# A graph-attention kernel that gets its second set of adjacency masks from memory instead of turning the first set on TensorE

## The chip, the cores and the metric

The kernel runs on one core of one Trainium2 chip. The metric is the device time of one execution in microseconds (us), the median of a few runs. Lower is better.

## The reference, cut to what matters

Eight graphs of 3000 nodes with 64 features go through a graph-attention layer with four heads and then through three graph convolutions. Both layers use the same 0/1 adjacency matrix `adj` (8 x 3000 x 3000, float32, about 0.5% ones).

```python
# layer 0, for each graph and head
scores = f_self @ f_other                       # 3000 x 3000
masked = a * scores
masked = where(masked >= 0, masked, 0.2 * masked) / 4
masked = masked + where(a == 0, -1e9, 0)
attn   = softmax(masked, axis=-1) * (a != 0)
h      = relu(attn @ feats + bias)
x      = layernorm(x + h)
# layer 1: three times H = act(A @ (H Wm^T) + H Ws^T + b), then x = layernorm(x + H)
```

## The kernel before, in words

A chunk is 500 rows of one graph's attention matrix (four tiles of 125 rows, `CT`, `P`, `C`), so a graph has six chunks (`NC`). Each chunk goes through two passes.

Pass A works on rows. A unit is one row tile, one head and 1000 columns; a chunk has 48 units (`UNITS`). TensorE makes the scores into PSUM (L458 to L460, two matmuls of 500 columns). VectorE adds the mask piece `M16` and takes the row maximum (L703, a custom instruction and the read of its accumulator). Once in twelve units four tiny VectorE instructions (L712, L716, L719, L721) make the softmax shift of a row tile, which TensorE turns (L481) and ScalarE copies (L979).

Pass B works on the turned matrix, one unit being one tile of 125 columns and two heads. TensorE makes the scores again with rows and columns exchanged (L502). VectorE applies relu and adds the turned mask `MT` (L730). TensorE adds a second product, which carries the quarter-weight part and the shift (L515). ScalarE takes the exponential into `E` (L988). For every second unit TensorE multiplies `E` by the values (L527, eight instructions in float32).

Pass B of a chunk runs beside pass A of the next. Every engine has its own instruction list, written out step by step. In step r of a body, TensorE does `exponent_b` of unit r-7, `scores_a` of unit r, `values_b` where due, a turn where due, and `scores_b` of unit r-5 (L532 to L550); VectorE does `maximum_a` of unit r and then `relu_b` of unit r-5 (L757 to L773); ScalarE does its due copy and then the exponential of unit r-6 (L991). A graph therefore has these stages:

- a steady stage, `body(b, 1)` to `body(b, 5)`, 240 steps with both passes;
- pass B alone, `body(b, 6)` and a few steps more, 48 units, with three PSUM places in rotation; the nodes are centred on VectorE meanwhile (L808);
- the convolutions (L622 on, matmuls at L645), with the projections of the next graph and all 48 units of pass A of its chunk 0 put between the matmuls, two units every 12 slots (L604 to L610).

The adjacency is read once, in pieces of one row tile by 1000 columns (488 KB, twelve per chunk, `PIECES`). SyncE issues the load of piece p into `A32` (two buffers) as soon as the mask of piece p-2 is made (L357). GpSimd makes the mask in bfloat16, 0 or -2^35, into `M16` (three buffers, L1112), once the maximum of piece p-3 is done. TensorE turns each mask piece with eight 125 x 125 transposes (L475 to L477; the plan at L67 puts piece p at step 4p+1), and ScalarE copies the result from PSUM into `MT`, which holds two whole chunks (L976). From `MT` GpSimd makes the 8-bit adjacency `AT` for the convolutions, 125 x 3000 at a time (L1119). The rest of `MT` serves as work space for the convolutions (`M3`, `SQUARES`, `WL`, L175 to L200). The scores of a pass-B unit wait until the whole exponential of the unit that held the place before is done (L495, L499), and the exponential waits for both matmuls of `exponent_b`.

## Time and profile before

| | us |
|---|---|
| median of 3 runs (lowest, highest) | 7182.49 (7179.69, 7187.9) |
| the profiled execution's own time | 7177.85 |
| span of the profiled execution, first to last instruction | 7175.8 |
| TensorE matmuls busy in it | 6538.0 (91%) |
| VectorE busy | 5922.1 (83%) |
| ScalarE busy | 3176.1 (44%) |
| GpSimd busy | 1201.2 (17%) |

One execution is profiled. PE is TensorE's matmuls, PEld its weight loads, DVE VectorE, ACT ScalarE, POOL GpSimd, SPq the DMA queue of SyncE. The mean granted TensorE clock is 0.983 of full speed. Busy shares are averages over stages with different limits, so the stages have to be read one by one; the times below are us from the start of the span, and graph 0 has its steady stage at about 150 to 705, pass B alone at 707 to 804, the convolutions at 812 to 1025. The pattern repeats for the other seven graphs, except that the last has no next graph to prepare.

### The profile page before, as it was taken

To read this page: it belongs to the slowest core of one execution; us is meant where nothing else is said; L and a number is where in the kernel's file an instruction comes from. 1 tells how busy PE (TensorE), PEld (TensorE's weight loads), DVE (VectorE), ACT (ScalarE), POOL (GpSimd) and SP (SyncE) were. 2 spreads that over 40 slices of the span, in tenths; PEclk is the share of its full clock that TensorE was granted. 3 is DMA by queue.
4 is the path that set the end of the run, shared out by engine and by line. 5 is a ranking of instruction groups with operands and counts; after the bars stand their busy time and mean duration, and the time that the engine had idled before them with its cause. 6 is when DMAs were issued, how large, how long until landed. Compare 5 with 4: busy or idle time off the path is not lost.

```text
span 7175.8 us, 102028 instructions
## 1 busy us (share of the span) xinstructions
PE 6538.0 (91%) x40566; PEld 2930.4 (41%) x40566; DVE 5922.1 (83%) x8885; ACT 3176.1 (44%) x3538; POOL 1201.2 (17%) x823
## 2 busy tenths in 40 slices
PE   6999999999999999999999999999999999999989
PEld 3333443334433344333443334433344333443334
DVE  6999569994799947999489994899948999389981
ACT  2555325553255533555235552355523555145550
POOL 1221022210222102221022210222102221022200
PEclk8999999999999999999999999999999999999999
DMA  3111121111211122110211102111021110211100
GB/s 92 55 59 46 25 73 55 60 43 34 70 58 59 35 45 64 56 62 29 53 60 56 60 29 55 60 57 59 25 61 55 61 62 18 64 61 58 61 12 5
DMA packets 196181, 368.57 MB, mean 51 GB/s; under 512 B 83771, under 2 KB 120635, under 8 KB 195707
## 3 DMA queue, kind: packets, MB, share of 16 engines
q1 hardware_dynamic: 195706, 362.05, 16.7%
q8 instruction: 322, 5.28, 0.3%
q14 instruction: 153, 1.25, 0.1%
HBM read 337.43 MB, written 24.58 MB: 50 GB/s over the span
## 4 chain that ended last, share of the span: by engine, by line
PE 60%; DVE 25%; ACT 11%; issue 2%; DMA 1%; SPq 0%; POOL 0%; DVEq 0%; ACTq 0%; POOLq 0%
PE pB L645 16%; PE pB L502 11%; DVE pA L703 11%; PE pO L527 11%; ACT E L988 11%; DVE pB L730 10%; PE pB L515 8%; PE pA L459 6%; PE pB L459 1%; PE pB L649 1%; PE pO L563 1%; PE misc L477 1%; PE misc L437 1%; DMA A<-in_adj 1%; DVE cm L703 1%
## 5 line engine op out<-in xcount | busy, mean ns | idle before, releaser
L988 ACT ACTIVATE E<-pB 125x1000 f32<-125x1000 f32 x2168 | 2170.0, 1004 | 2192.6 <-PE pB L515 2192.4
L730 DVE SCALAR_TENSOR_TENSOR pB<-pB,MT 125x1000 f32<-125x1000 f32 x2168 | 2645.2, 1220 | 127.0 <-PE pB L502 123.0
L703 DVE CUSTOM_DVE_ANT_0 pA<-pA,M 125x1000 f32<-125x1000 f32 x2088 | 2501.0, 1198 | 284.8 <-PE pA L459 234.6
L502 PE MATMUL pB<-FS,FO 96*125 96x500 bf16 x4336 | 1386.8, 402 | 375.2 <-ACT E L988 373.2
L459 PE MATMUL pA<-FO,FS 96*125 96x500 bf16 x4176 | 1313.5, 396 | 107.7 <-DVE cm L703 73.9
L1112 POOL TENSOR_SCALAR M<-A 125x1000 bf16<-125x1000 f32 x576 | 591.2, 1026 | 4449.4 <-DVE cm L703 2149.3
L515 PE MATMUL pB<-FQ,FO 98*125 98x500 bf16 x4336 | 1292.0, 379 | 0.5 <-DVE pB L730 0.2
L645 PE MATMUL pB<-AT,MT 125*64 125x500 fp8e4 x10368 | 1186.2, 377 | 37.7 <-DVE MT L878 37.6
L527 PE MATMUL pO<-E,VA 125*17 125x500 f32 x9216 | 1193.3, 590 | 4.8 <-ACT E L988 4.8
L502 PEld LDWEIGHTS pB<-FS,FO 96*125 96x125 bf16 x4336 | 432.0, 136 | 1434.2 <-ACT E L988 1373.9
L976 ACT COPY MT<-misc 125x1000 bf16<-125x1000 bf16 x576 | 574.1, 997 | 521.6 <-PE misc L477 521.3
L645 PEld LDWEIGHTS pB<-AT,MT 125*64 125x64 bf16 x10368 | 552.7, 110 | 602.3 <-issue 163.2
L515 PEld LDWEIGHTS pB<-FQ,FO 98*125 98x125 bf16 x4336 | 584.2, 138 | 445.4 <-issue 115.9
L459 PEld LDWEIGHTS pA<-FO,FS 96*125 96x125 bf16 x4176 | 459.9, 137 | 712.3 <-DVE cm L703 505.3
L1119 POOL TENSOR_SCALAR AT<-MT 125x3000 uint8<-125x3000 bf16 x192 | 519.9, 2708 | 1238.5 <-ACT MT L976 1235.4
L873 DVE TENSOR_TENSOR OT<-pO,MT 125x512 f32<-125x512 f32 x72 | 49.8, 692 | 519.1 <-ACT MT L1025 519.1
L477 PEld LDWEIGHTS misc<-ident,M 125*125 125x125 bf16 x4608 | 368.7, 141 | 96.2 <-issue 8.3
L477 PE MATMUL misc<-ident,M 125*125 125x125 bf16 x4608 | 370.0, 225 | 2.7 <-POOL M L1112 2.7
L527 PEld LDWEIGHTS pO<-E,VA 125*17 125x17 f32 x9216 | 152.7, 95 | 445.6 <-issue 417.4
L703 DVE DVE_READ_ACCUMULATOR2_ANT cm<- 125x1 f32 x2304 | 325.3, 141 | 0.0
L703 DVE CUSTOM_DVE_ANT_0 pB<-pB,M 125x1000 f32<-125x1000 f32 x216 | 266.1, 1232 | 0.0
L1062 ACT ACTIVATE HT<-pB,bcol 128x500 f32<-128x500 f32 x72 | 48.8, 678 | 324.8 <-PE pB L645 324.8
(90 smaller groups left out, 2520.5 us busy)
## 6 DMA issues: line engine op xcount, KB each, us to landing
A<-in_adj SPq DMA_DIRECT2D x576, 488.3 KB
scratch<-E SPq DMA_DIRECT2D x48, 375.0 KB, 2.7
FO<-scratch SPq DMA_DIRECT2D x48, 375.0 KB, 12.1
FS<-scratch SPq DMA_DIRECT2D x288, 62.5 KB, 4.2
E<-in_x SPq DMA_DIRECT2D x48, 125.0 KB
X<-in_x SPq DMA_DIRECT2D x16, 375.0 KB
out<-H SPq DMA_DIRECT2D x8, 750.0 KB
MT<-in_L_gnn_Ws SPq DMA_DIRECT2D x6, 16.0 KB
```

What stands on the lines that cost most here:

```text
L459: last = mm(bank_a(k, u)[0:P, a, 0:C], FS[:, slot(k, 3), h, P * t:P * t + P], FO[0:KS, h, PIECE * j + C * a:PIECE * j + C * a + C], start= ...
L477: last = nc.tensor.transpose(misc16[0:P, s, 0:P], M16[:, i % 3, P * s:P * s + P], id16)
L502: last = mm(bank_b(k, u)[0:P, a, 0:C], FO[0:KS, h, P * i:P * i + P], FS[:, slot(k, 3), h, :], start=True, stop=True)
L515: last = mm(bank_b(k, u)[0:P, a, 0:C], FO[0:KX, h, P * i:P * i + P], FQ[:, slot(k, 2), h, :], start=False, stop=True, skip_group_check=True)
L527: last = mm(pO[32 * h:32 * h + V, 0:C], VA[:, i, h, :], E[0:P, (2 * i + h // 2) % 4, C * (h % 2):C * (h % 2) + C], start=(i == 0), stop=(i ...
L645: last = mm(bank[F * h:F * h + F, 0:C], M3[:, l % 2, t, a, :], AT[:, tile, N // 2 * h + C * j:N // 2 * h + C * j + C].bitcast(FP8), start= ...
L703: v.tensor_tensor_reduce(pu, pu, banks(M16[:, p % 3, :]), 1.0, NEG, ALU.add, ALU.max, cm[:, p // NJ % 2, h, p % NJ:p % NJ + 1]).then_inc(m ...
L730: v.scalar_tensor_tensor(out=pu, in0=pu, scalar=0.0, op0=ALU.max, in1=MT[:, slot(k, 2), i, :].unsqueeze(1).broadcast_to([P, 2, C]), op1=AL ...
L976: cp(MT[:, slot(c, 2), BPP * j:BPP * j + BPP, P * t:P * t + P], misc16[0:P, :, 0:P]).then_inc(placed[kind], 1)
L988: nc.scalar.activation(banks(E[0:P, u % 4, :]), bank_b(k, u)[0:P, :, 0:C], ACT.Exp, scale=0.2).then_inc(exp_done, 1)
L1112: g.tensor_scalar(M16[:, p % 3, :], A32[:, p % 2, :], -1.0, BIG, ALU.add, ALU.mult).then_inc(m16_ready, 1)
L1119: g.tensor_scalar(AT[:, :, q:q + P], MT[:, slot(k, 2), :, P * t:P * t + P], ONE8 / BIG, ONE8, ALU.mult, ALU.add).then_inc(at_done, 1)
```

## The change

The host lays out a second copy of the adjacency, turned and cut by chunk, `in_adj_turned`, of the same size and type as `adj`. SyncE loads it in pieces of two column tiles by 500 rows (488 KB) into `AT32`, alternating with the loads of the rows. Each adjacency load is now two DMAs, of 112 and of 13 partitions. GpSimd makes the turned mask from `AT32` into `MT`, a ring of four pieces, and `AT` from the same `AT32`. TensorE's mask transposes and ScalarE's mask copies are gone. The exponential of a unit is two instructions of 500 columns, each released by its own matmul, and each half of the next scores waits for its own half of the exponential. `M3`, `SQUARES` and `WL` lie in a buffer of their own, `M3S`.

```diff
+ROWS = (slice(0, 112), slice(112, P))
...
-    plan = [(4 * p + 1, "mask", p, 0) for p in range(PIECES)]
+    plan = []
...
-        MT = sb("MT", [P, 2, T, C], BF16)
+        MT = sb("MT", [P, RING, 2, C], BF16)
+        AT32 = sb("AT32", [P, 2, 2, C], F32)
+        M3S = sb("M3S", [P, 2 * T * 3 * F], BF16)
...
-            def load_rows(b, run, k):
-                for p in range(PIECES):
-                    if k == 1 and p == 3 and b >= 1:
-                        store_result(b - 1)
-                    sp.wait_ge(m16_ready, upto(run, k, PIECES, p + 1))
+            def load_rows(b, run, k, p):
+                sp.wait_ge(m16_ready, upto(run, k, PIECES, p + 1))
+                apart(sp)
+                for rows in ROWS:
+                    sp.dma_start(A32[rows, p % 2, :], adj_v[b, first_tile(k) + p // NJ, p % NJ, rows, :]
+                                 ).then_inc(a_in[p % 2], 16)
+            def load_turned(b, k, q):
+                e = k * PIECES + q
+                if b * NC * PIECES + e >= 2:
+                    sp.wait_ge(at_done, b * (NC * PIECES) + e - 1)
                     apart(sp)
-                    sp.dma_start(A32[:, p % 2, :], adj_v[b, first_tile(k) + p // NJ, p % NJ]
-                                 ).then_inc(a_in[p % 2], 16)
+                for rows in ROWS:
+                    sp.dma_start(AT32[rows, q % 2, :, :], adjt[b, k, rows, 2 * q:2 * q + 2, :]
+                                 ).then_inc(t_in[q % 2], 16)
...
-                load_rows(b, b, 1)
-                load_queries(2, 2)
-                for k in range(2, NC - 1):
-                    load_rows(b, b, k)
-                    sp.wait_ge(sm_full, upto(b, k - 1, UNITS, 0))
-                    apart(sp)
-                    load_queries(k + 1, (k + 1) % 3)
-                sp.wait_ge(y_out, (b + 1) * 16)
-                apart(sp)
-                for h in range(2):
-                    sp.dma_start(X1_by_tile[:, h, :, :], x_v[b, :, HALF * h:HALF * h + HALF, :]).then_inc(x_res, 16)
-                load_rows(b, b, NC - 1)
-                sp.wait_ge(sx_full, (b + 1) * (NC * UNITS))
+                for k in range(1, NC):
+                    for p in range(PIECES):
+                        if k == 1 and p == 3 and b >= 1:
+                            store_result(b - 1)
+                        load_rows(b, b, k, p)
+                        load_turned(b, k - 1, p)
+                    if k == 1:
+                        load_queries(2, 2)
+                    elif k + 1 < NC:
+                        sp.wait_ge(sm_full, upto(b, k - 1, UNITS, 0))
+                        apart(sp)
+                        load_queries(k + 1, (k + 1) % 3)
+                    if k == NC - 2:
+                        sp.wait_ge(y_out, (b + 1) * 16)
+                        apart(sp)
+                        for h in range(2):
+                            sp.dma_start(X1_by_tile[:, h, :, :], x_v[b, :, HALF * h:HALF * h + HALF, :]
+                                         ).then_inc(x_res, 16)
+                for p in range(PIECES):
+                    load_turned(b, NC - 1, p)
...
-                if kind == "mask":
-                    pe.wait_ge(m16_ready, upto(b, k, PIECES, i + 3))
-                    for s in range(BPP):
-                        last = nc.tensor.transpose(misc16[0:P, s, 0:P], M16[:, i % 3, P * s:P * s + P], id16)
...
-                if place < 2:
-                    pe.wait_ge(exp_done, upto_b(b, k, UNITS, u + 1))
-                elif place == 2:
+                if place == 2:
                     pe.wait_ge(max_done, upto(b, NC, UNITS, 1))
-                else:
-                    pe.wait_ge(exp_done, upto_b(b, k, UNITS, u))
                 for a in range(2):
                     h = 2 * pair + a
+                    if place < 2:
+                        pe.wait_ge(exp_done, upto_b(b, k, 2 * UNITS, 2 * u + 1 + a))
+                    elif place > 2:
+                        pe.wait_ge(exp_done, upto_b(b, k, 2 * UNITS, 2 * u - 1 + a))
...
-                    last = mm(bank_b(k, u)[0:P, a, 0:C], FO[0:KX, h, P * i:P * i + P], FQ[:, slot(k, 2), h, :],
-                              start=False, stop=True, skip_group_check=True)
-                last.then_inc(sx_full, 1)
+                    mm(bank_b(k, u)[0:P, a, 0:C], FO[0:KX, h, P * i:P * i + P], FQ[:, slot(k, 2), h, :],
+                       start=False, stop=True, skip_group_check=True).then_inc(sx_full, 1)
...
-                if u == 0:
-                    dve.wait_ge(placed["mask"], nth(b, k, "mask", PIECES - 1))
+                e = u // 4
+                if u % 4 == 0:
+                    dve.wait_ge(mt_ready, upto(b, k, PIECES, e + 1))
                 dve.wait_ge(sm_full, upto(b, k, UNITS, u + 1))
-                i = u // PAIRS
                 pu = bank_b(k, u)[0:P, :, 0:C]
                 v.scalar_tensor_tensor(out=pu, in0=pu, scalar=0.0, op0=ALU.max,
-                                       in1=MT[:, slot(k, 2), i, :].unsqueeze(1).broadcast_to([P, 2, C]),
+                                       in1=MT[:, e % RING, u // PAIRS % 2, :].unsqueeze(1).broadcast_to([P, 2, C]),
...
-                if kind == "mask":
-                    t, j = i // NJ, i % NJ
-                    cp(MT[:, slot(c, 2), BPP * j:BPP * j + BPP, P * t:P * t + P], misc16[0:P, :, 0:P]
-                       ).then_inc(placed[kind], 1)
...
-                act.wait_ge(sx_full, upto(b, k, UNITS, u + 1))
-                if u >= 4 or not (isinstance(k, int) and k == 0):
+                if u >= 4 or k >= 1:
                     act.wait_ge(pv_done, upto(b, k, T, u // 2 - 1))
-                nc.scalar.activation(banks(E[0:P, u % 4, :]), bank_b(k, u)[0:P, :, 0:C], ACT.Exp, scale=0.2
-                                     ).then_inc(exp_done, 1)
+                for a in range(2):
+                    act.wait_ge(sx_full, upto(b, k, 2 * UNITS, 2 * u + a + 1))
+                    nc.scalar.activation(E[0:P, u % 4, C * a:C * a + C], bank_b(k, u)[0:P, a, 0:C], ACT.Exp, scale=0.2
+                                         ).then_inc(exp_done, 1)
...
-                    pool.wait_ge(turned["mask"], nth(b, k, "mask", p - 3))
...
-            def adjacency8(b, k, t):
-                pool.wait_ge(placed["mask"], nth(b, k, "mask", NJ * t + NJ - 1))
-                q = C * k + P * t
+            def mask_turned(b, k, q):
+                e = b * (NC * PIECES) + k * PIECES + q
+                pool.wait_ge(t_in[q % 2], upto(b, k, 16 * PIECES, (q // 2 + 1) * 32))
+                if e >= RING:
+                    pool.wait_ge(relu_done, (e - RING + 1) * 4)
                 apart(pool)
-                g.tensor_scalar(AT[:, :, q:q + P], MT[:, slot(k, 2), :, P * t:P * t + P], ONE8 / BIG, ONE8,
+                g.tensor_scalar(MT[:, q % RING, :, :], AT32[:, q % 2, :, :], -1.0, BIG, ALU.add, ALU.mult
+                                ).then_inc(mt_ready, 1)
+            def adjacency8(b, k, q):
+                if k == 0 and q == 0 and b >= 1:
+                    pool.wait_ge(acc_full, b * (LAYERS * GROUPS))
+                    apart(pool)
+                g.tensor_scalar(AT[:, 2 * q:2 * q + 2, C * k:C * k + C], AT32[:, q % 2, :, :], ONE8, 0.0,
                                 ALU.mult, ALU.add).then_inc(at_done, 1)
-            def chunk(b, k):
+            def first_masks(b):
                 for p in range(PIECES):
-                    if k >= 1 and p % NJ == NJ - 1 and p >= 2 * NJ - 1:
-                        adjacency8(b, k, p // NJ - 1)
-                    mask(b, k, p)
+                    mask(b, 0, p)
                     if p == 4:
-                        quarter(b, k)
-                    if k == 1 and 3 <= p < 3 + CT:
-                        if p == 3 and b >= 1:
-                            pool.wait_ge(acc_full, b * (LAYERS * GROUPS))
-                        adjacency8(b, 0, p - 3)
-                if k >= 1:
-                    adjacency8(b, k, CT - 1)
-            chunk(0, 0)
+                        quarter(b, 0)
+            first_masks(0)
             for b in range(B):
-                for k in range(1, NC):
-                    chunk(b, k)
+                for k in range(1, NC + 1):
+                    for q in range(PIECES):
+                        if k < NC:
+                            mask(b, k, q)
+                            if q == 4:
+                                quarter(b, k)
+                        if k == 1 and q < 2:
+                            mask_turned(b, 0, q)
+                            if q == 1:
+                                adjacency8(b, 0, 0)
+                                adjacency8(b, 0, 1)
+                        else:
+                            mask_turned(b, k - 1, q)
+                            adjacency8(b, k - 1, q)
...
+    turned = np.ascontiguousarray(inputs["adj"].reshape(B, NC, C, T, P).transpose(0, 1, 4, 3, 2))
```

Among what is left out: the wait counts that follow from two exponentials and two `sx_full` increments per unit, the wait of `SQUARES` on `at_done` (gone), and `convolutions` of TensorE waiting for `at_done` counted in pieces.

## Rows read from the trace of the kernel before

**Rows 1.** Stages of graph 0: busy us (instructions) of each engine, granted clock, DMA share, GB/s

```profile
180.00:690.00 510.00, 465.99 (x2685) 201.25 (x2682) 507.94 (x741) 279.03 (x296) 113.05 (x76) 1.00 0.17 56
...
725.00:800.00 75.00, 69.04 (x370) 24.18 (x368) 63.24 (x85) 44.35 (x48) 0.00 (x0) 1.00 0.00 1
...
826.00:1018.00 192.00, 191.65 (x1538) 99.38 (x1536) 87.78 (x158) 31.17 (x47) 17.25 (x16) 1.00 0.27 70
```

**Rows 2.** Groups of the steady stage, 180 to 660: busy, mean ns | idle before

```profile
L730 DVE SCALAR_TENSOR_TENSOR pB<-pB,MT 125x1000 f32<-125x1000 f32 x203 | 248.2, 1223 | 2.0 <-PE pB L502 2.0
...
L502 PE MATMUL pB<-FS,FO 96*125 96x500 bf16 x408 | 129.9, 400 | 36.1 <-ACT E L988 35.8
```

**Rows 3.** TensorE in time in the convolutions: start us, length us

```profile
988.64 0.58 PE L459 MATMUL pB<-FO,FS 96*125 96x500 bf16 x2
989.16 2.72 PE L645 MATMUL pB<-AT,MT 125*64 125x500 fp8e4 x24
...
992.28 0.58 PE L459 MATMUL pB<-FO,FS 96*125 96x500 bf16 x2
...
993.26 2.72 PE L645 MATMUL pB<-AT,MT 125*64 125x500 fp8e4 x24
```

**Rows 4.** Chain of waits, pass B alone: start us, length us

```profile
743.24 0.64 PE pB L502 x2
743.88 0.96 PE pO L527 x8
744.84 0.58 PE pA L515 x2
...
745.45 1.01 ACT E L988
```

**Rows 5.** Lines L1000 and L1062, instructions of 500 columns on ScalarE: ns min/median/max

```profile
L1000 ACT COPY OT<-pO x48: 557/569/570, 275.0 to 6989.0; 128x500 f32<-128x500 f32 x48
...
L1062 ACT ACTIVATE HT<-pB,bcol x72: 677/678/679, 840.2 to 7158.7; 128x500 f32<-128x500 f32 x72
```

**Rows 6.** The two changes of stage: chain of waits from 1030, timeline at 708

```profile
1036.61 0.85 PE misc L477 x8
...
708.04 1.09 PE L502 MATMUL pB<-FS,FO 96*125 96x500 bf16 x2 [1.09 <-ACT E L988]
```

**Rows 7.** Lines L796 and L719, and timelines: GpSimd beside VectorE

```profile
L796 DVE TENSOR_TENSOR X<-X,mean x24: 692/1429/1431, 991.6 to 7161.9; 125x512 f32<-125x512 f32 x24
...
L719 DVE CAST shift<-mx x192: 158/167/915, 103.6 to 6898.8; 125x4 bf16<-125x4 f32 x192
...
1016.90 1.03 POOL L1112 TENSOR_SCALAR M<-A 125x1000 bf16<-125x1000 f32 x1 [8.63 <-DVE cm L703]
1017.03 1.43 DVE L796 TENSOR_TENSOR X<-X,mean 125x512 f32<-125x512 f32 x1
...
336.86 1.20 DVE L703 CUSTOM_DVE_ANT_0 pA<-pA,M 125x1000 f32<-125x1000 f32 x1
...
340.38 1.21 DVE L730 SCALAR_TENSOR_TENSOR pB<-pB,MT 125x1000 f32<-125x1000 f32 x1
...
342.68 0.17 DVE L719 CAST shift<-mx 125x4 bf16<-125x4 f32 x1
...
343.86 0.16 DVE L721 TENSOR_TENSOR shift<-mx,shift 125x4 bf16<-125x4 f32 x1
...
338.30 1.03 POOL L1112 TENSOR_SCALAR M<-A 125x1000 bf16<-125x1000 f32 x1 [1.99 <-DVE cm L703]
...
1055.35 2.70 POOL L1119 TENSOR_SCALAR AT<-MT 125x3000 uint8<-125x3000 bf16 x1
```

**Rows 8.** DMA alone with adjacency loads, and GpSimd's masks behind them

```profile
84.00:90.00 6.00, 4.71 (x15) 2.07 (x16) 5.08 (x9) 1.00 (x1) 1.75 (x2) 1.00 0.32 129
...
87.54 1.03 POOL L1112 TENSOR_SCALAR M<-A 125x1000 bf16<-125x1000 f32 x1 [2.81 <-DMA A<-in_adj]
91.28 1.03 POOL L1112 TENSOR_SCALAR M<-A 125x1000 bf16<-125x1000 f32 x1 [2.72 <-DMA A<-in_adj]
```

More of the change, by code:

```diff
@@ L47 @@
 LAYERS = 3
+RING = 4
+ROWS = (slice(0, 112), slice(112, P))
 PAIRS = H // 2
@@ L79 @@
 PLAN = turn_plan()
-assert PLAN[-1][1:] == ("mask", PIECES - 1, 0)
 def back(k, n):
@@ L125, in unit_b, with build @@
     return (c, u) if exists(c) else (None, -1)
-def build(nc, x, adj, kernel, att1, att2, bias, wm, ws, bb, out):
+def build(nc, x, adj, adjt, kernel, att1, att2, bias, wm, ws, bb, out):
     scratch = nc.dram_tensor("scratch", (3, 2 * HD, N), BF16, kind="Internal").ap()
@@ L172, in build @@
         rstd = sb("rstd", [P, T], F32)
-        work = MT[:, 1, :, :].rearrange("p t c -> p (t c)")
-        M3 = work[:, 0:2 * T * 3 * F].rearrange("p (s t a f) -> p s t a f", s=2, a=3, f=F)
-        assert 2 * T * 3 * F <= T * C
-        SQUARES = MT[:, 0, :, :].rearrange("p t c -> p (t c)").bitcast(F32)[:, 0:CT * F].rearrange(
-            "p (t f) -> p t f", f=F)
+        M3 = M3S[:, :].rearrange("p (s t a f) -> p s t a f", s=2, a=3, f=F)
+        SQUARES = M3S[:, :].bitcast(F32)[:, T * 3 * F // 2:T * 3 * F // 2 + CT * F].rearrange("p (t f) -> p t f", f=F)
         REST = OT[0:P, :]
@@ L197, in build @@
         assert at + 3 * C // 2 <= 4 * PIECE and 2 * HD == 128
-        WL = MT[0:F, 1, :, :].rearrange("p t c -> p (t c)").bitcast(F32)[:, 0:2 * LAYERS * 2 * F].rearrange(
+        WL = M3S[0:F, :].bitcast(F32)[:, 0:2 * LAYERS * 2 * F].rearrange(
             "p (m i c) -> p m i c", m=2 * LAYERS, i=2)
@@ L239, in build @@
         shift_done = sem("shift_done")
-        turned = {"mask": sem("mask_turned"), "shift": sem("shift_turned"), "result": sem("result_turned")}
-        placed = {"mask": sem("mask_placed"), "shift": sem("shift_placed"), "result": sem("result_placed")}
+        t_in = [sem("t_in0"), sem("t_in1")]
+        mt_ready = sem("mt_ready")
+        turned = {"shift": sem("shift_turned"), "result": sem("result_turned")}
+        placed = {"shift": sem("shift_placed"), "result": sem("result_placed")}
         at_done = sem("at_done")
@@ L298, in bank_b @@
             return (pB[:, 1, :, :], pB[:, 0, :, :], pA[:, :, :])[i % 3] if i >= 0 else pB[:, u % 2, :, :]
-        PER_CHUNK = {"mask": PIECES, "shift": CT, "result": 1}
+        PER_CHUNK = {"shift": CT, "result": 1}
         def nth(b, k, kind, i):
@@ L381, in start_graph @@
                 load_queries(0, 0)
-                load_rows(b, run, 0)
+                for p in range(PIECES):
+                    load_rows(b, run, 0, p)
             start_graph(0, 0)
@@ L1096, in quarter @@
                 if k >= 2:
-                    pool.wait_ge(sx_full, upto(b, back(k, 1), UNITS, 0))
+                    pool.wait_ge(sx_full, upto(b, back(k, 1), 2 * UNITS, 0))
                 apart(pool)
@@ L1141, in _ @@
                 if b + 1 < B:
-                    chunk(b + 1, 0)
+                    first_masks(b + 1)
 _INS = ["x", "adj", "L0_gnn_kernel", "L0_gnn_attention_kernel", "L0_gnn_attention_kernel_2", "L0_gnn_bias",
```

21 lines of the change are left out of this document (11 added, 10 removed).

## The prediction

> **What bounds the kernel now.** I read the page for the slices, then the table of stretches by stage, because an average over this kernel means little. In the steady stage VectorE is busy 507.94 of 510 us [rows 1], and its second big instruction waits 2.0 us in 480 [rows 2]. TensorE is behind it: its scores of pass B wait 36.1 us for an exponential, and nobody loses by it. In the convolutions TensorE is busy 191.65 of 192 us [rows 1]. In pass B alone neither is full (69.04 and 63.24 of 75 us), which means a loop of waits; the chain shows it, four links that repeat every two units [rows 4]: scores 0.64, values 0.96, second product 0.58, exponential 1.01, with gaps of 0.02 and 0.04, in all 3.25 us. So the same edit is worth something different in each stage. The sum is made against the profiled execution's 7177.85 us, which lies 4.6 us under the median of the runs.
>
> **Mask transposes and copies, steady stage.** Twelve groups of eight transposes and twelve copies a chunk go. VectorE hides them: removing them gives TensorE and ScalarE room and the stage nothing. If that cover were gone, it would be 0.46 us a group.
>
> **Mask transposes in the convolutions.** Here TensorE is the bound. Without a turn the step from the second scores to the next convolution matmul takes 989.16 - 988.64 = 0.52 us, with a turn 993.26 - 992.28 = 0.98 [rows 3], so a turn costs 0.46 us on the path. There are 12 per graph, in the seven graphs that have a successor: 12 x 0.46 x 7 = **38.6 us** saved. The ScalarE copies lay beside it. VectorE has 87.78 of 192 us busy [rows 1], so it can follow.
>
> **Half exponentials, pass B alone.** 500 columns take 0.22 us on TensorE (24 convolution matmuls, run two at a time, in 2.72 us [rows 3]; I take them for the score matmuls too). The first exponential can start after one matmul (0.58 - 0.22 = 0.36), and after the second exponential only one matmul of the next scores is left (0.64 - 0.22 = 0.42). No exponential of 500 columns is in the trace. The nearest ScalarE instructions of 500 columns are a copy of 0.57 us and one with a bias operand of 0.68 [rows 5]. A copy of 1000 columns and an exponential of 1000 take alike (about 1.00), so I take 0.57, and 0.52 for the first of two, since consecutive ones overlap by 0.05. The loop becomes 0.96 + 0.36 + 0.02 + 0.52 + 0.57 + 0.04 + 0.42 = 2.89 us, against 3.25. With 0.68 it is 3.11. VectorE would then be the next bound: 63.24 us for the 46 units of that stretch, 2.75 us for two, and more in the first three quarters, where it centres nodes. I therefore take 0.25 of the 0.36 us, for 24 pairs and 8 graphs: **48 us**; bounds 0 (VectorE or the masks of GpSimd fill the gain) and 0.36 x 24 x 8 = 69.
>
> **Half exponentials, steady stage.** The end of the scores moves forward by about 0.2 us, and the rare waits of VectorE shrink: 2.0 us in 480, or 18 us over all steady stages. I take half, **9 us**; bounds 0 and 18.
>
> **Changes of stage.** After the convolutions TensorE runs at half clock for some steps; a turn there is a link of the chain with 0.85 us [rows 6], two per graph: 1.7 x 7 = **12 us**. On entering pass B alone TensorE waits 1.09 us for an exponential, and its next two matmuls take 1.09 us instead of 0.64 [rows 6]. Each of about three such loops loses 0.3 us by the halves: **8 us**. Bounds 0 and twice as much for both.
>
> **Loads.** The adjacency traffic doubles: per piece of four units (9.3 us; 203 units, with a few records missing, in 480 us [rows 2]) two loads of 488 KB. With only such loads in flight the DMA engines are 0.32 busy at 129 GB/s, and masks come 3.74 us apart [rows 8]. Were the new loads no quicker, two need 7.5 of 9.3 us. That fits, since a row piece is asked for eight steps before GpSimd can use it, and a turned piece likewise; it is thin when the query loads come between. The Trainium skill, "DMA: Bandwidth & Descriptors", section "Why a DMA increments its semaphore by 16 and not by 1", says that a copy is spread over the largest number up to 16 that divides its outer size, which makes 5 of 125 rows, 16 of 112 and 13 of 13. Five of sixteen is the 0.32 of the row, and by that rule the new pairs of DMAs are about three times as quick and the first mask 3 us earlier, so that the sum would be 3 us lower. I take 0 for the loads; bounds -4 and +10. SyncE issues four DMAs a piece in place of one and waits in turn for `mask` and `adjacency8`; both come within 3.2 us of each other on GpSimd, so neither stream holds the other long. The result's store stands before the piece p=3 as before.
>
> **GpSimd.** Per piece it now makes a mask, a turned mask and an 8-bit piece, the last between 2.70 / 3 = 0.90 and 1.03 us by elements [rows 7]: 3.1 of 9.3 us, formerly 1.9. A turned piece is released when the relu of the piece four back is done and is read 13 steps later, so the new wait of VectorE at every fourth relu (with the next maximum behind it) costs nothing. `M3S` and the dropped wait of `SQUARES` cost nothing either.
>
> **What GpSimd does to VectorE.** While a mask was made from 1016.90 to 1017.93, L796 took 1.43 us, against 0.69 at best, and the cast L719 has once taken 0.915 instead of 0.167 [rows 7]: such instructions wait for GpSimd's. L703 and L730, with one input in PSUM, don't. GpSimd's three instructions now follow a fixed rhythm, so I place them. The mask starts 1.44 us after the maximum of step 11 starts (338.30 - 336.86). The turned mask is released by the relu of step 12 (340.38 + 1.21, plus the 0.18 that the mask needed): 341.77 to 342.80. The 8-bit piece follows at 342.88 to 343.91. L719 starts at 342.68 and L721 at 343.86, each 0.12 us or less before a GpSimd end. So they slip through, and I take 0 on balance (some late masks hit L721 today, which stops). Bounds: -15, and 0.9 us for each of the 8 x 5 x 4 = 160 shifts, +144.
>
> **Sum:** 38.6 + 48 + 9 + 12 + 8 = 116 us; 7178 - 116 = 7062.
>
> **Rivals.**
>
> *The exponential halves buy little.* ScalarE's fixed part is paid twice, or VectorE fills the gap. For it: the row of 0.68, and VectorE at 2.75 of 2.89. Against: ScalarE has 30 of 75 us free. Without the 48 and the 8 us: 7118.
>
> *GpSimd holds VectorE up (slower).* The place is the shift of a row tile in the steady stage. If the 8-bit piece gets hold before L719, L719 waits for its whole length, about 0.9 us, on the engine that is the bound, 160 times: 7062 + 144 = 7206. It decides from a stall of 116 / 160 = 0.73 us a shift. For it: L719 would only have to start 0.2 us later than at 342.68, and with one more small instruction before it, as in one of the four shifts of a chunk, it nearly does. Against: in the other three it misses. The Trainium skill, "SBUF — State Buffer", section "SBUF: two separate sides", says that one pair of SBUF ports is shared by VectorE and GpSimd and locked for a whole instruction; L796's 1.43 us agrees.
>
> *Loads come late.* The query loads between two chunks and the store of the result push masks beyond their step: 48 boundaries at 2 to 4 us give 7062 + 150 = 7212. Against: 17 steps pass between the request and the use of a row piece, some 39 us.
>
> *TensorE's clock falls, or the turned work was covered in the convolutions too.* With the transposes gone TensorE works less in the steady stage. Against the first: three of four steps have no turn today, and the granted clock there is 1.00 [rows 1]. The second would leave 7062 + 51 = 7113; only the chain's links speak, and they are against it. A clock at half would cost hundreds of us.
>
> **How the numbers follow.** No change means within 0.2%, 14 us, about what a measurement of this kernel can tell. Forecast 0.62, halves buy little 0.13, GpSimd holds VectorE up 0.13, loads late 0.05, the last pair 0.07 (half of it faster). The first two and 0.03 make faster 0.78; slower 0.15, from the port, the loads and a fallen clock; the rest, 0.07, is same, where part of the port's stall meets a smaller gain. The range: below, the upper bounds of the terms that add up (21 for the halves, 9, 20, 4) give 7008. Above, it reaches over the second case into the port's case, to 7190, which leaves out its worst part, the late loads and the clock.
>
> **What would show it.** Right: no L477 and no L976; the convolution stretch of a graph shorter by 5.5 us; a pair of units in pass B alone at 2.9 to 3.0 us, with its exponentials at about 0.57; the steady step as long as before with VectorE still full; L719 and L721 mostly at 0.16. Wrong: L719 or L721 with medians near 1 us; L703 waiting for M or L730 for MT; an exponential at 0.68; the granted clock below 1.00 in the steady stage.

## The result, and the profile after

The changed kernel takes 7089.5 us (median; 7084.9 to 7096.1), beside 7184.2 for the kernel before on the same chip: a ratio of 0.987, with an interval of 0.985 to 0.989, so about 95 us or 1.3% faster. The forecast was 7062, 27 us lower; the result lies inside the range. The profiled execution took 7086.9 us with a span of 7085.1, against a span of 7175.8 before, so the two traces show 90.7 of the 95 us.

The page of the kernel after, busy time by engine:

```profile
PE 6514.0 (92%) x35958; PEld 2574.2 (36%) x35958; DVE 5931.2 (84%) x8885; ACT 2795.4 (39%) x5266; POOL 1861.4 (26%) x1783
```

Its table of stretches, graph 0: the steady stage, pass B alone while nodes are centred, pass B alone after that, the convolutions (columns as in [rows 1]).

```profile
180.00:690.00 510.00, 470.62 (x2253) 168.14 (x2254) 508.00 (x744) 244.83 (x461) 173.64 (x167) 1.00 0.41 109
715.00:755.00 40.00, 37.46 (x206) 13.70 (x199) 38.17 (x55) 25.80 (x51) 13.10 (x13) 1.00 0.28 76
772.00:788.00 16.00, 16.00 (x92) 6.00 (x90) 12.86 (x12) 11.34 (x23) 0.00 (x0) 1.00 0.01 2
826.00:1000.00 174.00, 173.17 (x1332) 84.84 (x1330) 81.85 (x148) 16.75 (x31) 18.25 (x17) 1.00 0.37 81
```

VectorE is the bound of the steady stage as before and TensorE that of the convolutions; the clock is full in both. What is new is in the column of GpSimd, the last of the engines (173.64 in the first row). It is busy 173.64 us in the steady stage (113.05 in [rows 1]) and 13.10 of 40 in pass B alone, where it had nothing to do in the row of before.

The groups of 180 to 660 us, to set beside [rows 2]:

```profile
L743 DVE SCALAR_TENSOR_TENSOR pB<-pB,MT 125x1000 f32<-125x1000 f32 x205 | 250.5, 1222 | 2.0 <-PE pB L516 2.0
...
L516 PE MATMUL pB<-FS,FO 96*125 96x500 bf16 x408 | 149.4, 411 | 12.2
```

L743 is the old L730 and L516 the old L502. TensorE's idle time before these scores fell from 36.1 to 12.2 us, but VectorE's own wait stands at 2.0 us as before.

**Where the time went.** I cut each trace at the same events: the accumulator read of unit 12 of chunk 1, the last one of pass A, the first square root, and the last ACTIVATE of the convolutions. The sums over the graphs, in us, are worked out from the traces:

| kernel | median | ratio [95%] | steady, 8 | B alone, 8 | convolutions, 7 | change to next graph, 7 |
|---|---|---|---|---|---|---|
| before | 7184 | 1 | 4292 | 754 | 1548 | 223 |
| after | 7089 | 0.987 [0.985, 0.989] | 4281 | 711 | 1515 | 220 |
| e1 | 7163 | 0.996 [0.995, 0.998] | 4277 | 773 | 1516 | 240 |
| e2 | 7111 | 0.989 [0.988, 0.991] | 4288 | 688 | 1548 | 222 |
| e3 | 7094 | 0.987 [0.985, 0.988] | 4281 | 711 | 1523 | 224 |
| e4 | 7186 | 1.000 [0.999, 1.001] | 4305 | 752 | 1548 | 220 |
| e5 | 7128 | 0.992 [0.990, 0.993] | 4282 | 711 | 1551 | 222 |
| e6 | 7094 | 0.987 [0.986, 0.989] | 4278 | 711 | 1518 | 227 |
| e7 | 7071 | 0.984 [0.982, 0.985] | 4277 | 689 | 1518 | 230 |
| e8 | 7164 | 0.997 [0.996, 0.998] | 4361 | 711 | 1515 | 223 |
| e9 | 7073 | 0.984 [0.983, 0.985] | 4277 | 695 | 1517 | 225 |
| e10 | 7092 | 0.987 [0.986, 0.989] | 4298 | 695 | 1513 | 228 |
| e11 | 7155 | 0.996 [0.994, 0.997] | 4283 | 766 | 1516 | 230 |

The start and the last graph's convolutions, some 170 us each, move by 1 us here (start 170.9 to 169.7). From before to after: convolutions -33.3, pass B alone -42.8, steady -11.5, changes to the next graph -2.8, the rest -0.2; in all -90.6. Each row of the table is one execution. In the columns that an experiment leaves alone, the steady stage agrees within some 6 us (4277 to 4283), and the changes to the next graph do not agree better than within 10 (220 in the kernel after, 225 in e9, 230 in e7), so small differences in the last column say little.

### The profile page after: what moved, and what is told of

It reads as the page before. It is cut to its first block and busy times, and to the rows that moved or that the text cites. A ratio compares the mean times of both kernels' runs of the same rounds, so it can differ in the third digit from the quotient of the medians.

```text
span 7085.1 us, 97585 instructions
## 1 busy us (share of the span) xinstructions
PE 6514.0 (92%) x35958; PEld 2574.2 (36%) x35958; DVE 5931.2 (84%) x8885; ACT 2795.4 (39%) x5266; POOL 1861.4 (26%) x1783
## 5 line engine op out<-in xcount | busy, mean ns | idle before, releaser
L996 ACT ACTIVATE E<-pB 125x500 f32<-125x500 f32 x4336 | 2304.7, 585 | 2433.8 <-PE pB L529 2433.7
L743 DVE SCALAR_TENSOR_TENSOR pB<-pB,MT 125x1000 f32<-125x1000 f32 x2168 | 2641.1, 1219 | 71.3 <-PE pB L516 69.8
L516 PE MATMUL pB<-FS,FO 96*125 96x500 bf16 x4336 | 1572.3, 411 | 121.5 <-ACT E L996 10.6
L529 PE MATMUL pB<-FQ,FO 98*125 98x500 bf16 x4336 | 1295.8, 380 | 12.3 <-DVE pB L743 12.2
L658 PE MATMUL pB<-AT,M3S 125*64 125x500 fp8e4 x10368 | 1186.1, 377 | 37.6 <-DVE M3S L889 37.5
L540 PE MATMUL pO<-E,VA 125*17 125x500 f32 x9216 | 1191.5, 589 | 3.9 <-ACT E L996 3.9
L516 PEld LDWEIGHTS pB<-FS,FO 96*125 96x125 bf16 x4336 | 511.3, 135 | 1557.8 <-ACT E L996 1405.1
L1128 POOL TENSOR_SCALAR MT<-AT 125x1000 bf16<-125x1000 f32 x576 | 590.3, 1025 | 1510.5 <-issue 1471.4
L658 PEld LDWEIGHTS pB<-AT,M3S 125*64 125x64 bf16 x10368 | 552.9, 110 | 629.0 <-issue 196.2
L1136 POOL TENSOR_SCALAR AT<-AT 125x1000 uint8<-125x1000 f32 x576 | 590.9, 1026 | 151.5 <-PE pB L658 107.0
L884 DVE TENSOR_TENSOR OT<-pO,M3S 125x512 f32<-125x512 f32 x72 | 49.8, 692 | 520.5 <-ACT M3S L1033 520.5
L540 PEld LDWEIGHTS pO<-E,VA 125*17 125x17 f32 x9216 | 152.7, 95 | 420.9 <-ACT E L996 359.1
L986 ACT COPY FQ<-misc 2x500 bf16<-2x500 bf16 x192 | 109.9, 573 | 448.8 <-PE misc L495 441.2
L703 DVE TENSOR_TENSOR E<-misc,E 128x500 f32<-128x500 f32 x48 | 32.6, 679 | 189.2 <-ACT E L975 189.2
```

The lines of the kernel that those rows point to most:

```text
L516: last = mm(bank_b(k, u)[0:P, a, 0:C], FO[0:KS, h, P * i:P * i + P], FS[:, slot(k, 3), h, :], start=True, stop=True)
L529: mm(bank_b(k, u)[0:P, a, 0:C], FO[0:KX, h, P * i:P * i + P], FQ[:, slot(k, 2), h, :], start=False, stop=True, skip_group_check=True).then ...
L540: last = mm(pO[32 * h:32 * h + V, 0:C], VA[:, i, h, :], E[0:P, (2 * i + h // 2) % 4, C * (h % 2):C * (h % 2) + C], start=(i == 0), stop=(i ...
L658: last = mm(bank[F * h:F * h + F, 0:C], M3[:, l % 2, t, a, :], AT[:, tile, N // 2 * h + C * j:N // 2 * h + C * j + C].bitcast(FP8), start= ...
L743: v.scalar_tensor_tensor(out=pu, in0=pu, scalar=0.0, op0=ALU.max, in1=MT[:, e % RING, u // PAIRS % 2, :].unsqueeze(1).broadcast_to([P, 2, C]),
L986: cp(FQ[KS:KX, slot(c, 2), :, P * i:P * i + P], misc16[KS:KX, 0:H, 0:P]).then_inc(placed[kind], 1)
```

## The experiments

### e1: the mask change alone

The kernel after, with one exponential of 1000 columns a unit as before.

```diff
-                for a in range(2):
-                    act.wait_ge(sx_full, upto(b, k, 2 * UNITS, 2 * u + a + 1))
-                    nc.scalar.activation(E[0:P, u % 4, C * a:C * a + C], bank_b(k, u)[0:P, a, 0:C], ACT.Exp, scale=0.2
+                act.wait_ge(sx_full, upto(b, k, 2 * UNITS, 2 * u + 2))
+                nc.scalar.activation(banks(E[0:P, u % 4, :]), bank_b(k, u)[0:P, :, 0:C], ACT.Exp, scale=0.2
```

> The changed kernel with one exponential of 1000 columns per unit again, all else as changed. Theory A (the halves shorten the loop of pass B alone): the stretch from the last maximum of a graph to its first square root goes from 88.9 back to 93.4 us or more, the half-clock matmuls on entering it come back, and the steady stage stays as it is, about 535 us for 227 steps: 7089 + 43 = 7132 us, ratio to the kernel before 0.993. Theory B (the gain of that stage came with the masks, the halves do little): 7089 to 7100, and the stretch stays near 89.

It took 7162.5 us, 25 us less than the kernel before in the same series (7187.8). The traces show half of that (the profiled execution of before lies under its median): 32 us gained in the convolutions and 15 in the steady stage, 18 lost in pass B alone and 17 in the changes to the next graph. So the time fits neither theory: the halves carry 73 us on top of this kernel, where Theory A had 43. The steady stage's gain is there without them.

### e2: the half exponentials alone

The kernel before, with the exponentials halved; its transposes of masks stay.

```diff
-                act.wait_ge(sx_full, upto(b, k, UNITS, u + 1))
...
-                nc.scalar.activation(banks(E[0:P, u % 4, :]), bank_b(k, u)[0:P, :, 0:C], ACT.Exp, scale=0.2
-                                     ).then_inc(exp_done, 1)
+                for a in range(2):
+                    act.wait_ge(sx_full, upto(b, k, 2 * UNITS, 2 * u + a + 1))
+                    nc.scalar.activation(E[0:P, u % 4, C * a:C * a + C], bank_b(k, u)[0:P, a, 0:C], ACT.Exp, scale=0.2
+                                         ).then_inc(exp_done, 1)
```

> The kernel before with half exponentials alone. Theory A: 7184 - 43 = 7141 us (ratio 0.994), all of it in pass B alone; the convolutions and the steady stage unchanged. Since GpSimd rests in pass B alone here, its hold on VectorE can't cost anything: if that hold ate gain in the changed kernel, the stretch falls below 88.9 us, to 85 to 87, and the time to 7115 to 7130. Theory B: 7175 to 7184.

It took 7110.6 us, 74 less than before. Pass B alone fell from 754 to 688 us, which is 23 us less than in the kernel after, though the loop is the same. In e2 GpSimd rests in pass B alone, in the kernel after it doesn't; e7 tests that. The steady stage moved by 4 us. The gains of e1 (25) and e2 (74) add up to 99 us, about the 95 of both together.

The undisturbed loop of the kernel after, all engines in time:

```profile
775.69 1.03 PE L540 MATMUL pO<-E,VA 125*17 125x500 f32 x8
...
776.65 0.64 PE L529 MATMUL pB<-FQ,FO 98*125 98x500 bf16 x2
...
777.17 1.07 ACT L996 ACTIVATE E<-pB 125x500 f32<-125x500 f32 x2 [0.93 <-PE pB L529]
...
778.29 0.13 PEld L516 LDWEIGHTS pB<-FS,FO 96*125 96x125 bf16 x1 [0.34 <-ACT E L996]
...
778.65 1.03 PE L540 MATMUL pO<-E,VA 125*17 125x500 f32 x8
```

From one values product (L540) to the next are 2.96 us: 0.96 to the second product, 0.52 to the first exponential, 1.07 for the two exponentials, and 0.41 with the one matmul of scores behind them.

### e3: each load as one DMA

The kernel after, `ROWS` of one slice, and the counts of the loads halved with it.

```diff
-ROWS = (slice(0, 112), slice(112, P))
+ROWS = (slice(0, P),)
```

> The changed kernel with each adjacency load as one DMA of 125 partitions. Theory A (the loads are covered either way): 7089 to 7105 us; masks come about 3 us later, so that now and then one falls on L734 in the steady stage (some 10 us, as in the kernel before). Theory B (the split is what makes the doubled traffic bearable): L716 waits for M or L743 for MT in the steady stage, and the time rises by 30 us or more.

7093.6 us, the same ratio as after. Twice the adjacency traffic in the old, slower form is hidden too, as far as the whole time tells; the profiled execution of e3, its slowest, is 14.5 us longer than that of the kernel after, 8 of them in the convolutions. GpSimd in time at the start, e3 first, then the kernel after:

```profile
84.64 1.03 POOL L1118 TENSOR_SCALAR M<-A 125x1000 bf16<-125x1000 f32 x1 [82.81 <-DMA A<-in_adj]
88.49 1.03 POOL L1118 TENSOR_SCALAR M<-A 125x1000 bf16<-125x1000 f32 x1 [2.82 <-DMA A<-in_adj]
```

```profile
83.53 1.02 POOL L1118 TENSOR_SCALAR M<-A 125x1000 bf16<-125x1000 f32 x1 [81.71 <-DMA A<-in_adj]
85.11 1.02 POOL L1118 TENSOR_SCALAR M<-A 125x1000 bf16<-125x1000 f32 x1 [0.55 <-DMA A<-in_adj]
```

The first mask comes 1.1 us and the second 3.4 us earlier with two DMAs. In the table of stretches for 84 to 90 us the DMA engines of e3 are 0.32 busy at 129 GB/s, as in [rows 8]; those of the kernel after 0.62 at 164. The start is 4.5 us longer in e3 (174.2 us, against 169.7). The Trainium skill, "DMA: Bandwidth & Descriptors", section "Why a DMA increments its semaphore by 16 and not by 1", spreads a copy over the largest number up to 16 that divides its outer size. By that rule 125 rows go over five engines and 112 over sixteen. The 0.32 is five of sixteen, and the 0.62 is higher but not all sixteen.

### e4: two DMAs a load in the kernel before

```diff
-                    sp.dma_start(A32[:, p % 2, :], adj_v[b, first_tile(k) + p // NJ, p % NJ]
-                                 ).then_inc(a_in[p % 2], 16)
+                    for rows in ROWS:
+                        sp.dma_start(A32[rows, p % 2, :], adj_v[b, first_tile(k) + p // NJ, p % NJ, rows, :]
+                                     ).then_inc(a_in[p % 2], 16)
```

> The kernel before with each adjacency load as two DMAs of 112 and 13 partitions, all else as before. Theory A (late masks make GpSimd hold up L721 in the steady stage, and quicker loads end that): the steady stages shorten by 8 to 14 us in all, 7184 - 11 = 7173 us, and L721 is above 0.3 us a few times instead of 21. Theory B (the steady gain of 11.5 us came from the half exponentials or the missing transposes): 7181 to 7187.

No gain: 1.000. The steady stage of the profiled execution is 13 us longer. I had thought that quicker loads explained the steady gain, since GpSimd's instructions, 14 of them late masks, hit the shift's last step (L721) 21 times in the kernel before, 15.5 us over its undisturbed length. With quick loads these hits fell to 7, and none is a mask. All seven come from the 8-bit piece of 2.70 us and leave the step 1.76 us long, 11.3 us in all. And the cast ahead of it is now hit 22 times (over 0.25 us long), 15 times by a mask, 10.2 us. So the hits grew from 16.2 to 21.5 us.

In addition TensorE's clock was at its lower level at the start of some of the steady stages (0.65 to 0.92 granted in the first 20 us of five of seven), and VectorE waited 8.5 us for TensorE there, against 2.2 in the kernel before. That theory fell. What counts is where a GpSimd instruction stands when the shift comes, not that it comes early.

### e5 and e6: the turns of the masks put back

The kernel after, with eight transposes of a constant at every fourth step: in chunk 0, which runs in the convolutions (e5), or in chunks 1 to 5 (e6). Nothing reads them.

```diff
+                for s in range(BPP):
+                    nc.tensor.transpose(misc16[0:P, s, 0:P], id16, id16)
...
+                if k == 0 and r < UNITS and r % 4 == 1:
+                    turn_again(b, k, r)
```

> The changed kernel with eight 125 x 125 transposes of the identity issued again on TensorE at every fourth step of chunk 0 (12 groups a graph), nothing waits for them. Theory A (a turn costs TensorE 0.46 us where it is the bound): seven convolution stages grow from 1515 to 1548 to 1554 us, 7089 + 36 = 7125 us (ratio 0.992). Theory B (the convolutions got shorter because ScalarE's copies or the waits around the turns went): under 10 us, 7090 to 7099.

> The same transposes in chunks 1 to 5 and not in chunk 0 (480 groups). Theory A (VectorE hides them in the steady stage): steady stages within 5 us of 4281 in sum, 7089 to 7101 us; the change from convolutions to steady stage may move by 1 us a graph either way, since a turn at half clock is 0.85 us long but keeps TensorE busier. Theory B (they were part of the steady gain): at 0.05 us or more a group, 7113 us and up.

In the convolutions 84 groups cost 35.5 us, 0.42 each; the whole kernel lost 39 us. In chunks 1 to 5, 480 groups cost nothing that can be measured (7094.0 us, steady stage 4278). The same instructions have a price where TensorE is the bound and none where VectorE is. In the changes to the next graph e6 is 6 us longer than the kernel after; e7 and e9, which put nothing back, are 9 and 5 us longer, so that this isn't clear of what the column varies by.

### e7: GpSimd nearly at rest in pass B alone

The kernel after; for the last chunk the turned mask and the 8-bit piece are made for one column of a tile alone. The other columns are left out, and the last chunk's part of `AT` is zero but for these columns.

```diff
-                g.tensor_scalar(MT[:, q % RING, :, :], AT32[:, q % 2, :, :], -1.0, BIG, ALU.add, ALU.mult
+                g.tensor_scalar(MT[:, q % RING, :, 0:w], AT32[:, q % 2, :, 0:w], -1.0, BIG, ALU.add, ALU.mult
...
+                            mask_turned(b, k - 1, q, 1 if k == NC else C)
+                            adjacency8(b, k - 1, q, 1 if k == NC else C)
```

> The changed kernel in which GpSimd makes only one column per tile of the last chunk's turned masks and 8-bit adjacency (two short instructions a piece in place of two of 1.03 us); the rest of both is left out, so what pass B of the last chunk and the convolutions compute is not the reference's. Theory A (GpSimd holds VectorE up while it centres nodes): the stretch in pass B alone goes from 711 to about 688 us in sum, the value of the half exponentials alone: 7089 - 23 = 7066 us (ratio 0.983). Theory B (VectorE's own work fills the loop at 88.9 us): the stretch stays at 705 to 711.

Pass B alone fell from 711.3 to 688.7 us, the 688 of e2. The two GpSimd instructions a piece cost 23 us there, and through VectorE. VectorE and GpSimd of the kernel after in time, and the values products around them:

```profile
759.85 1.03 PE L540 MATMUL pO<-E,VA 125*17 125x500 f32 x8
760.01 1.02 POOL L1136 TENSOR_SCALAR AT<-AT 125x1000 uint8<-125x1000 f32 x1
760.14 0.92 DVE L846 TENSOR_SCALAR var<-var 125x4 f32<-125x4 f32 x1
...
760.96 1.20 DVE L743 SCALAR_TENSOR_TENSOR pB<-pB,MT 125x1000 f32<-125x1000 f32 x1
...
763.20 1.03 PE L540 MATMUL pO<-E,VA 125*17 125x500 f32 x8
```

An instruction of four columns (L846, 0.156 us in the median) takes 0.92 us and ends with GpSimd's. The mask's addition (L743) behind it starts 0.8 us late, and this turn of the loop takes 3.35 us in place of 2.96. Line L839, from the kernel after, then from e7 (ns, min/median/max):

```profile
L839 DVE TENSOR_TENSOR H<-H,mean x48: 406/421/1157, 721.1 to 6902.2; 125x256 f32<-125x256 f32 x48
```

```profile
L839 DVE TENSOR_TENSOR H<-H,mean x48: 411/416/426, 720.7 to 6887.6; 125x256 f32<-125x256 f32 x48
```

Without GpSimd's work beside it, the tail to 1157 is gone. Over the eight stages the centring (L833 to L846) is 28 us busier in the kernel after than in e7, against the 23 us that the stages lost. All of it is in L837, L839, L842 and L846; the reductions L835 and L844 are as long in both. The Trainium skill, "SBUF — State Buffer", section "SBUF: two separate sides", names the pair of ports that the two engines share and that is held for a whole instruction; the end of L846 together with GpSimd's agrees.

### e8: one more GpSimd instruction between mask and 8-bit piece

The kernel after, in chunks 1 to 4.

```diff
+                if 1 <= k < NC - 1:
+                    pool.wait_ge(jk, (b * (NC - 2) + k - 1) * PIECES + q)
+                    g.tensor_scalar(JK[:, :], AT32[:, q % 2, 0, :], -1.0, BIG, ALU.add, ALU.mult).then_inc(jk, 1)
```

> The changed kernel with one more GpSimd instruction of 500 columns (about 0.53 us, into a tile nobody reads) between the turned mask and the 8-bit piece, in the 48 pieces of chunks 1 to 4 of each graph. It moves the 8-bit piece back by 0.6 us, onto L734, which starts 1.18 us after L732. Theory A (GpSimd holds VectorE up, and the changed kernel escapes it by 0.1 us): L734 grows by 0.4 to 0.6 us in 128 shifts, the steady stages by 45 to 75 us, to 7135 to 7165 us (ratio 0.993 to 0.998). Theory B (GpSimd's load as such doesn't matter in the steady stage): 7087 to 7095.

The slower-side rival, made real: 7164.3 us, steady stage +80. The line of the shift's last step (L736 here, L734 in the kernel after), and e8 in time:

```profile
L736 DVE TENSOR_TENSOR shift<-mx,shift x192: 148/725/918, 102.3 to 6895.6; 125x4 bf16<-125x4 f32 x192
```

```profile
343.88 1.03 POOL L1141 TENSOR_SCALAR AT<-AT 125x1000 uint8<-125x1000 f32 x1
...
344.19 0.73 DVE L736 TENSOR_TENSOR shift<-mx,shift 125x4 bf16<-125x4 f32 x1
```

Its median is 725 ns in place of 155; 131 of 192 are hit. The inserted instruction is 0.61 us long and pushes the 8-bit piece over the place of the shift. In the kernel after, the same place:

```profile
340.92 0.17 DVE L732 CAST shift<-mx 125x4 bf16<-125x4 f32 x1
...
342.11 0.15 DVE L734 TENSOR_TENSOR shift<-mx,shift 125x4 bf16<-125x4 f32 x1
```

```profile
340.01 1.02 POOL L1128 TENSOR_SCALAR MT<-AT 125x1000 bf16<-125x1000 f32 x1 [2.44 <-issue]
341.11 1.02 POOL L1136 TENSOR_SCALAR AT<-AT 125x1000 uint8<-125x1000 f32 x1
```

The cast starts 0.11 us before the turned mask ends at 341.03, the last step 0.02 us before the 8-bit piece ends at 342.13, and neither is longer for it.

### e9: a ring of ten masks

If GpSimd may run ahead, it can do the last chunk's pieces before pass B alone. Nothing is left out.

```diff
-RING = 4
+RING = 10
...
-                e = u // 4
+                e = (b * NC + k) * PIECES + u // 4
...
-                    dve.wait_ge(mt_ready, upto(b, k, PIECES, e + 1))
+                    dve.wait_ge(mt_ready, e + 1)
...
-                g.tensor_scalar(MT[:, q % RING, :, :], AT32[:, q % 2, :, :], -1.0, BIG, ALU.add, ALU.mult
+                g.tensor_scalar(MT[:, e % RING, :, :], AT32[:, q % 2, :, :], -1.0, BIG, ALU.add, ALU.mult
```

> The changed kernel with a ring of ten turned-mask pieces in place of four, so that GpSimd makes eight of the last chunk's twelve pieces while the steady stage still runs. Theory A: the stretch in pass B alone falls from 711 by 10 to 18 us, and with the turned mask released right after the mask, the 8-bit piece ends ahead of the shift's instructions, so that the steady stage is as long or 0 to 5 us shorter: 7066 to 7079 us (ratio 0.984). Theory B (the earlier pieces meet other instructions of VectorE, those of finish_step and the shift): steady stages longer by 10 us or more, which eats the gain.

7072.6 us (7070.6 to 7073.0), ratio 0.984 [0.983, 0.985]: faster than both kernels (the kernel after has 0.987 [0.985, 0.989], in another series). Pass B alone gives 16.8 of e7's 22.6 us back, by buffers alone.

### e10: GpSimd's 8-bit pieces later in the change of graph

The kernel of e9, with the third mask of chunk 1 ahead of the first two 8-bit pieces of a graph, which now wait for the layernorm of the graph before, and not only for the last reader of `AT`.

```diff
+                    pool.wait_ge(y_done, b * GROUPS)
+                    apart(pool)
...
+                            if k == 1 and q == 2:
```

> The kernel with the ring of ten, in which GpSimd makes mask 2 of chunk 1 first and the first two 8-bit pieces of a graph only once the layernorm of the graph before is done (in place of right after its convolutions). Theory A (part of what the turns gave at the change from convolutions to steady stage went to GpSimd holding up the layernorm): the seven changes shorten from 225 by 7 to 18 us in sum, to 7054 to 7066 us. Theory B (that change of stage hangs on VectorE's own work and TensorE's half clock): 220 to 226 as before, 7070 to 7075 us. If the later start makes mask 3 late, L716 waits for M and the sum grows.

It missed: 7091.8 us. The change to the next graph stayed at 228 us, and the steady stage grew by 21 us. This order is no better, and the trace shows where the loss lies. The first 20 us of the steady stage of the second graph, in the tables of stretches of e9 and then of e10:

```profile
1910.00:1930.00 20.00, 17.91 (x88) 6.48 (x87) 20.00 (x30) 9.20 (x18) 14.94 (x15) 1.00 0.89 224
```

```profile
1910.00:1930.00 20.00, 18.06 (x64) 6.39 (x65) 16.07 (x24) 5.90 (x11) 13.09 (x12) 0.66 0.87 226
```

VectorE was busy all of the time in e9 and 16.07 of 20 us in e10. In the first 10 us of these seven stages the granted clock was 0.61 to 0.83 in e10 and 1.00 in e9, and VectorE waited 15.5 us in all for TensorE in the first 20, in e9 not at all. So the spell at the lower clock reached past the change into the steady stage. Why it lasted longer stays open.

### e11: e1 with the transposes put back in chunks 1 to 5

e1 is slow in the changes of stage (240 us, against 223 before). Either the missing TensorE work keeps the clock down there, or GpSimd's new work does it.

```diff
+                if 1 <= k < NC and r < UNITS and r % 4 == 1:
+                    turn_again(b, k, r)
```

> The changed kernel with whole exponentials and with the transposes of the identity back in chunks 1 to 5 (480 groups on TensorE, nothing waits for them). With whole exponentials alone the seven changes from convolutions to steady stage took 239.6 us against 223.0 before. Theory A (without turns TensorE does too little there and gets its full clock back later): the changes fall back to 221 to 228 us, and the time to 7145 to 7155 us, below the 7162.5 of whole exponentials without turns, although TensorE does more. Theory B (GpSimd's added work made them longer): 237 us or more, 7160 us or more.

230 us, about half of the way back and between the two theories. The same stretch behind the first convolutions, from the tables of e1 and then of e11:

```profile
1017.00:1051.00 34.00, 24.89 (x78) 9.82 (x79) 29.14 (x45) 8.76 (x10) 9.38 (x10) 0.65 0.43 106
```

```profile
1017.00:1051.00 34.00, 24.32 (x116) 11.79 (x114) 30.30 (x48) 9.41 (x11) 9.11 (x9) 0.80 0.40 105
```

With 116 matmul instructions in place of 78 the granted clock was 0.80 in place of 0.65. Over the seven changes its mean was 0.73 against 0.65 (0.77 in the kernel before). The ratios of e1 and e11 overlap, so the gain rests on the stage sums, not on the whole time; there each of the seven changes of e11 (32.7 to 33.1 us) is shorter than each of e1 (34.1 to 34.5). What causes the other half stays open.

What the clock is worth shows within one execution. The first two such stretches of e9:

```profile
1007.00:1041.00 34.00, 25.92 (x84) 10.35 (x80) 29.36 (x47) 9.14 (x16) 9.15 (x9) 0.65 0.40 106
1879.00:1913.00 34.00, 24.95 (x87) 10.10 (x88) 31.85 (x52) 10.58 (x20) 9.18 (x10) 0.75 0.43 107
```

Its two changes with 0.65 took 33.5 and 33.6 us, the four with 0.75 took 31.4 to 31.5. But more TensorE work isn't a remedy by itself: in e6 the same transposes raised the clock of these stretches to 0.75 to 0.85, and its changes took 31.6 to 33.1 us, no less than in the kernel after (30.6 to 32.5).

## Why the prediction was right and where it was wrong

**Right: convolutions.** Forecast 38.6 us, measured 33.3, and e5 puts 35.5 back. The kernel after in time:

```profile
973.96 0.58 PE L477 MATMUL pB<-FO,FS 96*125 96x500 bf16 x2
974.48 1.88 PE L658 MATMUL pB<-AT,M3S 125*64 125x500 fp8e4 x16
```

Nearly every step now has the 0.52 us that [rows 3] showed for one without a turn (133 of 147 have 0.51 or 0.52, the others 0.57). A turn is worth 0.40 to 0.42 us in the sum, not 0.46. "Covered in the convolutions too" is refuted.

**Right: loads.** e3 shows them hidden in either form. The start gained 1.2 us, and the first mask began at 83.53 us, beside 83.69 before. The Trainium skill's rule ("DMA: Bandwidth & Descriptors", section "Why a DMA increments its semaphore by 16 and not by 1") had led to an estimate of 3 us for both, and both came out well below it.

**Right, by a thin margin: GpSimd at the shift.** The forecast put the turned mask 0.91 us ahead of the cast; it came 0.91 ahead. e8 shows that the rival was real and that 0.6 us of further GpSimd work would have brought it. The kernel sits on an edge of 0.11 and 0.02 us, which the forecast had seen (0.12 and 0.05).

**Missed: the step "half exponentials, pass B alone".** With the entry it was put at 56 us and gave 42.8. Two errors lie in it. The loop went to 2.96, not 2.89, since the first exponential starts 0.52 us after its product, not 0.38; but the cap put on it for VectorE (0.25 of 0.36) was not needed, and the halves by themselves gave 66 us (e2). What I left out is that the two new GpSimd instructions a piece move into this stage, where GpSimd had been at rest and VectorE centres nodes in SBUF. The lower bound names the masks of GpSimd, but the port was priced for the steady stage alone. It takes 23 us back (e7). That the number came out no further off is luck: the cap, 0.11 us less in each of 192 loops or 21 us, was set for VectorE's own work and nearly stood in for GpSimd's holds.

**Missed: "half exponentials, steady stage".** Forecast 9 us from VectorE's waits, and these did not change (2.0 us). The steady gain of 11.5 us comes with the mask change (e1: 15, e2: 4), so that 9 and 11.5 lie close by luck. By the trace it fits the hits of GpSimd on the shift's cast and last step: in the steady stages they add up to 16.2 us in the kernel before and 4.3 in the kernel after (six, on L732 and L734), 11.9 less. In e2, which kept its steady stage, they stand at 15.3, and in e1 at 1.7. The forecast named this as its lower bound of -15 and then took 0. e8 shows the price the other way: some 71 us of new hits on one line, and a steady stage 80 us longer. That the hits are the whole of the 11.5 us is read, not shown: no run removed the hits and nothing else; e4 only moved them.

**Missed: "changes of stage".** Forecast 12 us, measured 2.8 with the halves, and a loss of 17 without (e1). The turns went, but the same 34 us behind the convolutions now look so, in the table of stretches of the kernel after, and of the kernel before under it:

```profile
1009.00:1043.00 34.00, 24.93 (x86) 9.99 (x86) 31.56 (x49) 10.61 (x20) 10.01 (x10) 0.75 0.42 113
```

```profile
1025.00:1059.00 34.00, 26.41 (x118) 13.16 (x118) 30.40 (x49) 13.60 (x15) 4.60 (x3) 0.75 0.19 59
```

VectorE is 31.56 of 34 us busy, nearly full, beside TensorE at its lower clock, so a link of TensorE's chain taken out need not be time taken out. GpSimd works 10.01 us there, not 4.60, and hits the shift and the centring:

```profile
1014.33 1.02 POOL L1128 TENSOR_SCALAR MT<-AT 125x1000 bf16<-125x1000 f32 x1 [2.16 <-DMA AT<-in_adj_turned]
1014.60 0.78 DVE L732 CAST shift<-mx 125x4 bf16<-125x4 f32 x1
...
1015.43 1.04 POOL L1136 TENSOR_SCALAR AT<-AT 125x1000 uint8<-125x1000 f32 x1
1015.50 1.00 DVE L807 TENSOR_SCALAR mean<-mean 125x8 f32<-125x8 f32 x1
```

And the clock came back later with less TensorE work where the exponentials are whole (e1 and e11); in the seven stretches of this kind its mean is 0.74 in the kernel after and 0.77 before. These three are argued and not separated; e10 tried one order of GpSimd and failed.

**The sum.** Forecast less measured: convolutions 5.3, pass B alone with its entry 13.2, changes 9.2, steady -2.5, the rest -0.2; in all 25 us of the trace.

## What to carry to other kernels

When work moves to an engine that has time to spare, price it in every stage that it reaches, above all in those where that engine was at rest, by the neighbours that share its memory port. Splitting an instruction between a producer and a consumer pays where the chain is a loop of waits (66 us here) and next to nothing where an engine is full (4 us in a stage nearly six times as long). If a helper engine disturbs one stage, give it buffers to run ahead into another: six more places in the ring were worth 17 us there.

## What the runs showed of the hardware

- A VectorE instruction of four columns waits for a running GpSimd instruction like a large one: L846 took 0.92 us in place of 0.156. One that starts 0.02 to 0.11 us before GpSimd's ends wasn't lengthened (0.17 and 0.15 us).
- Two exponentials of 500 columns take 1.07 us together, one of 1000 columns 1.00: the split costs ScalarE 0.07 us. A single one took 0.587 in the median, closer to the copy of 0.57 than to the 0.68 of the instruction with a bias [rows 5].
- Adding TensorE work that nothing reads shortened the changes of stage with whole exponentials (240 to 230 us in e11 against e1), with a higher granted clock beside it. With half exponentials it did not (227 us in e6 against 220), though the granted clock was higher there too.
- With loads as two DMAs of 112 and 13 rows the core's DMA engines moved 164 GB/s from 84 to 90 us, with single ones of 125 rows 129 (e3), and the kernel's time didn't change by more than the noise.
